# Macaron block on one core: output bias as a matmul, keys' parts on ScalarE and GpSimd, another order of the first unit's far maxima

**Trace summary.** The page is one execution under the profiler, slowest core; times in us unless marked ns, Lnnn a source line. Parts: engine busy times, 40 slices in busy tenths (PEclk is TensorE's granted clock), DMA queues, the critical chain, the costliest instruction groups (busy, mean ns, idle before and its releaser), DMA issues.

```text
span 494.7 us, 12407 instructions
## 1 busy us (share of the span) xinstructions
PE 448.5 (91%) x4464; PEld 223.0 (45%) x4464; DVE 434.7 (88%) x1123; ACT 388.9 (79%) x731; POOL 210.5 (43%) x435
## 2 busy tenths in 40 slices
PE   1989369889999999999999999999999999999485
PEld 1344032345454454554555545545555544443252
DVE  4877865997999999999999999999999899757965
ACT  1865224568999999999999999999999778799152
POOL 6930038794635435373443635544354522210020
PEclk9979655658999999999999999999999999999958
DMA  4002899979988896988989798798979720000002
GB/s 135 1 0 81 218 295 359 359 236 362 317 267 256 252 349 222 301 284 249 280 258 341 223 301 278 236 285 262 335 231 285 228 76 5 4 2 0 0 1 85
DMA packets 82069, 102.14 MB, mean 206 GB/s; under 512 B 4884, under 2 KB 77916, under 8 KB 82008
## 3 DMA queue, kind: packets, MB, share of 16 engines
q1 hardware_dynamic: 81216, 100.86, 65.5%
q10 hardware_dynamic: 792, 0.50, 0.4%
HBM read 61.52 MB, written 39.44 MB: 204 GB/s over the span
## 4 chain that ended last, share of the span: by engine, by line
PE 78%; DVE 11%; DMA 3%; issue 3%; POOL 3%; ACT 2%; SPq 0%; DVEq 0%; ACTq 0%; POOLq 0%
PE ps L1354 24%; PE ps L1340 14%; PE ps L1331 10%; PE ps L1314 10%; PE ps L1290 6%; PE ps L1222 4%; PE ps L1231 2%; DVE far_max L1096 2%; PE ps L1371 2%; PE ps L1198 2%; DVE bias L1006 1%; DVE norms L948 1%; PE ps L1240 1%; DMA bias<-in_x 1%; DMA q<-max_row 1%
## 5 line engine op out<-in xcount | busy, mean ns | idle before, releaser
L881 ACT ACTIVATE probs<-ps 128x512 f32<-128x512 f32 x512 | 266.9, 617 | 13.3 <-PE ps L1340 11.9
L1314 PE MATMUL ps<-k,q 48*128 48x512 bf16 (+3 forms) x704 | 181.1, 336 | 1.8 <-DVE near_max L1093 1.1
L1093 DVE CUSTOM_DVE_ANT_0 score_copy<-ps,bias 128x512 bf16<-128x512 f32 x256 | 166.4, 688 | 10.3 <-PE ps L1314 7.4
L1096 DVE TENSOR_REDUCE far_max<-ps 128x1 f32<-128x512 f32 x256 | 165.6, 683 | 5.8 <-PE ps L1314 5.8
L1354 PE MATMUL ps<-probs,v_all 128*32 128x512 f32 x1024 | 137.2, 608 | 1.5 <-ACT probs L881 1.5
L1340 PE MATMUL ps<-q,k 51*128 51x512 bf16 (+3 forms) x704 | 132.1, 322 | 0.3 <-ACT qe_stage L874 0.2
L1331 PE MATMUL ps<-ident,bias 64*128 64x64 f32 x1408 | 112.1, 228 | 0.2
L1331 PEld LDWEIGHTS ps<-ident,bias 64*128 64x128 f32 x1408 | 105.6, 140 | 14.6 <-ACT probs L881 7.2
L874 ACT COPY qe_stage<-ps 128x512 f32<-128x512 f32 x128 | 74.5, 592 | 29.6 <-PE ps L1290 23.8
L1314 PEld LDWEIGHTS ps<-k,q 48*128 48x128 bf16 x704 | 55.7, 95 | 34.5 <-DVE far_max L1096 15.0
L688 POOL TENSOR_SCALAR_AFFINE_SELECT bias<-bias 128x384 f32<-128x384 f32 (+1 forms) x64 | 37.1, 580 | 64.9 <-DMA bias<-qe_dram 64.8
(11 more groups left out here) (102 smaller groups left out, 377.8 us busy)
## 6 DMA issues: line engine op xcount, KB each, us to landing
bias<-qe_dram SPq DMA_DIRECT2D x64, 768.0 KB, 7.8
qe_dram<-qe_stage SPq DMA_DIRECT2D x64, 512.0 KB, 8.9
q<-q_rows SPq DMA_DIRECT2D x32, 192.0 KB, 8.2
k<-k_rows SPq DMA_DIRECT2D x28, 102.0 KB
bias<-in_x SPq DMA_DIRECT2D x2, 512.0 KB, 5.7
out<-bias SPq DMA_DIRECT2D x4, 256.0 KB, 2.5
q_rows<-bias SPq DMA_DIRECT2D x1, 768.0 KB, 3.6
q_rows<-late_rows SPq DMA_DIRECT2D x1, 768.0 KB, 11.3
```

The source lines that it names most:

```text
L881: act.activation(probs[:, 4 * (n % 2) + t, :], ps[:, from_bank, :], ACT.Exp).then_inc(t_freed, 1)
L1093: dve.tensor_tensor_reduce(score_copy[:, t, :], ps[:, from_bank, :], bias[:, s, h, qt, :], 1.0, -3.0e38, ALU.add, ALU.max, near_max[:, par ...
L1096: dve.tensor_reduce(far_max[:, par, tile:tile + 1], ps[:, from_bank, :], AX_X, ALU.max).then_inc(s_freed, 1)
L1314: yield pe.matmul(out, q_set[rows, s, h, P * qt:P * qt + P], keys, start=True, stop=True)
```

**Timings so far.**

- time, median of 3 runs (lowest, highest): 494.27 us (493.76, 495.20)
- profiled execution: its own time, its span: 496.51 us, 494.7 us
- mean granted clock: 0.923
- busy, TensorE / VectorE / ScalarE / GpSimd: 448.5 / 434.7 / 388.9 / 210.5 us
- chain that ended last, by engine: PE 78%, DVE 11%, DMA 3%, issue 3%, POOL 3%, ACT 2%
- GpSimd's two additions of the bias in the front (L648): from 21.57 us, 4.90 us together
- granted clock in 27-30, 30-36, 62-75, 100-112 us: 0.97, 0.50, 0.50, 0.50
- granted clock in 466-470, 470-479, 480-495 us: 1.00, 0.50 to 0.52, 0.84

**Reference program.**

```python
def ffn(x):                                   # M = 64 channels, INNER = 16 units each
    s = einsum('btd,dm->btm', x, Win) + bin_
    h = relu(s[..., None] * W1 + b1)
    g = einsum('btmh,mh->btm', h, W2) + b2
    return einsum('btm,md->btd', g, Wout) + bout

def attention(x):                             # 16 heads of 8, 4 groups of keys and values
    q, k, v = x @ Wq.T * (1/8)**0.5, x @ Wk.T, x @ Wv.T      # split into heads
    scores = q k^T + einsum('bhqd,kqd->bhqk', q, E[clip(k - q, -127, 127) + 127])
    return (softmax(scores) v) @ Wo.T

x = x + 0.5 * ffn(layernorm(x))
x = x + attention(layernorm(x))
x = x + 0.5 * ffn(layernorm(x))
```

**Modification.**

1. `residual` adds the feed-forward's output to x itself. The bias comes from TensorE: `out_bias` writes a product of a row of ones with the bias row into the output banks, and `widen` accumulates on it. GpSimd's `x_biased_of` (four of them) and the halving of the bias are gone.
2. The first batch's keys are split by ScalarE (the two casts) and GpSimd (the two differences) in place of VectorE. VectorE splits the queries before it puts `e_rows` together.
3. The first load of queries is issued from ScalarE's queue. `ACT_FIRST` goes from 11 to 8: three more of the second feed-forward's relus are made after the first projections, and three fewer TensorE units are summed before them.
4. Behind the first eight stagings, TensorE's list alternates one far score and one `qe`, with the second batch's four projections among them; ScalarE's list follows.
5. The last feed-forward uses other banks, so that `out_bias(2)` and `out_bias(3)` stand ahead of `transposes(5)`.

```diff
-ACT_FIRST = 11
+ACT_FIRST = 8
-        bout = sb("bout", [P, D], F32)
+        bout = sb("bout", [1, D], F32)
+        one_row = sb("one_row", [1, P], F32)
-        FFN_S, FFN_HIDDEN = (2, 6, 6, 2), (3, 7, 5, 3)
-        FFN_OUT = ((0, 1), (4, 1), (4, 6), (0, 1))
+        FFN_S, FFN_HIDDEN = (2, 6, 6, 2), (3, 7, 5, 5)
+        FFN_OUT = ((0, 1), (4, 1), (4, 6), (7, 3))
# SyncE
-            load_q(0)
-            load_q(1)
+            load_q(sp, 1)
# GpSimd
-            pool.tensor_scalar(bout[:], bout[:], 0.5, None, ALU.mult).then_inc(bout_halved, 1)
-            for b in range(B):
-                pool.wait_ge(x_loaded[b], 16)
-                x_biased_of(b, x_in[b])
+            pool.memset(one_row[:], 1.0).then_inc(one_row_ready, 1)
...
+            pool.wait_ge(k_split_step, 1)
+            pool.tensor_tensor(k_rest[0], k32[0], k_split[0][:, 0, :], ALU.subtract).then_inc(k_split_step, 1)
+            pool.wait_ge(k_split_step, 3)
+            pool.tensor_tensor(k_split[0][:, 2, :], k_rest[0], k_split[0][:, 1, :], ALU.subtract).then_inc(k_split_step, 1)
             for quarter in range(4):
                 keep_last(0, quarter)
...
             rstd_of(4)
-            x_biased_of(0, x1[:, 0:QT, :])
             rstd_of(5)
-            pool.wait_ge(xn_ready, 6 * QT)
-            x_biased_of(1, x1[:, QT:2 * QT, :])
# ScalarE
             scale_q(0)
             shift_k(0)
-            relus(1, ACT_ORDER[1][ACT_FIRST:])
+            act.wait_ge(k_shifted, 2)
+            act.copy(k_split[0][:, 0, :], k32[0]).then_inc(k_split_step, 1)
+            relus(1, ACT_ORDER[1][ACT_FIRST:ACT_FIRST + 4])
+            act.wait_ge(k_split_step, 2)
+            act.copy(k_split[0][:, 1, :], k_rest[0]).then_inc(k_split_step, 1)
+            relus(1, ACT_ORDER[1][ACT_FIRST + 4:])
+            load_q(act, 0)
...
-            for j in range(8, Q_FIRST):
-                stage_qe(j)
-            scale_q(1)
-            shift_k(1)
+            for j in range(8, 13):
+                stage_qe(j)
+            scale_q(1, [0])
+            stage_qe(13)
+            scale_q(1, [1])
+            stage_qe(14)
+            shift_k(1, [0])
+            stage_qe(15)
+            shift_k(1, [1])
# VectorE
-            def residual(r, dst):
-                b = r % B
-                dve.wait_ge(x_biased_ready, r + 1)
+            def residual(r, src, dst):
                 ...
-                                             in1=flat(x_biased[b][:, 4 * c:4 * c + 4, :]),
+                                             in1=flat(src[:, 4 * c:4 * c + 4, :]),
...
+            dve.wait_ge(q_scaled, 2)
+            split_q()
             dve.wait_ge(e_step, 6)
             ... # e_rows
-            dve.wait_ge(q_scaled, 2)
-            split(q_split, q32, q_rest, q_split_step)
-            dve.wait_ge(k_shifted, 2)
-            dve.wait_ge(v_in_psum, 1)
-            split(k_split, k32, k_rest, k_split_step)
             hidden_sum(1)
# TensorE
+            def out_bias(r):
+                pe.wait_ge(bout_loaded, 16)
+                pe.wait_ge(one_row_ready, 1)
+                for t in range(QT):
+                    pe.matmul(ps[:, FFN_OUT[r][t // 4], P * (t % 4):P * (t % 4) + P], one_row[:], bout[:],
+                              start=(t % 4 == 0), stop=False, skip_group_check=True)
             def widen(r):
...
-                                     g_t[b][rows, P * (t % 4):P * (t % 4) + P], wout[rows, :], start=True, stop=True)
+                                     g_t[b][rows, P * (t % 4):P * (t % 4) + P], wout[rows, :], start=False, stop=True,
+                                     skip_group_check=True)
...
             bottleneck(1)
+            out_bias(0)
             widen(0)
             hidden_sum(1, range(PE_FIRST))
...
             for j in range(8):
                 qe(j)
+            out_bias(1)
             widen(1)
             for i in range(3):
                 far(i)
             transposes(3)
-            for j in range(8, 12):
-                qe(j)
-            for i in range(3, 6):
-                far(i)
-            for j in range(12, Q_FIRST):
-                qe(j)
-            for i in range(6, 9):
-                far(i)
+            for i in range(4):
+                far(3 + i)
+                qe(8 + i)
             project_q(1, [0])
+            far(7)
+            qe(12)
+            far(8)
+            project_q(1, [1])
             far(9)
+            qe(13)
             far(10)
-            project_q(1, [1])
+            project_k(1, [0])
             far(11)
+            qe(14)
             far(12)
-            project_k(1, [0])
+            project_k(1, [1])
             far(13)
+            qe(15)
             far(14)
-            project_k(1, [1])
             far(15)
...
+            out_bias(2)
+            pe.wait_ge(x2_ready, 2)
+            out_bias(3)
             transposes(5)
             bottleneck(3)
             widen(2)
```

More of the change, by code:

```diff
@@ L335, in macaron_attention @@
         x_in = [tiles(0), tiles(2)]
-        xn, xn_t, x_biased = [tiles(1), None], [part(1, T), None], [tiles(1), tiles(2)]
+        xn, xn_t, spare = [tiles(1), None], [part(1, T), None], [tiles(1), tiles(2)]
         xn[1], xn_t[1] = tiles(2), part(2, T)
@@ L361, in macaron_attention @@
         q_rest = [flat_of(x_in[0]), part(2, T)]
-        k32 = [v[0:2 * G * HD, :] for v in (flat_of(x_biased[0]), part(2, T))]
-        k_rest = [v[0:2 * G * HD, :] for v in xn_t]
+        k32 = [v[0:2 * G * HD, :] for v in (flat_of(spare[0]), part(2, T))]
+        k_rest = [v[0:2 * G * HD, :] for v in (flat_of(spare[1]), xn_t[1])]
         x_loaded = [sem(f"x_loaded{c}") for c in range(2)]
@@ L375, in macaron_attention @@
         diag_ready = sem("diag_ready")
-        bout_halved = sem("bout_halved")
+        one_row_ready = sem("one_row_ready")
         e_step = sem("e_step")
@@ L388, in macaron_attention @@
         xnt_by_dve = sem("xnt_by_dve")
-        x_biased_ready = sem("x_biased_ready")
         s_in_psum = sem("s_in_psum")
@@ L462, in flat, with load_q @@
             return v.rearrange("p t d -> p (t d)")
+        def load_q(eng, u):
+            if u >= QSETS:
+                eng.wait_ge(t_filled, T_DONE[u - QSETS])
+            if u == 0:
+                eng.wait_ge(q_stored, PARTS_STORED)
+            if u == QT:
+                eng.wait_ge(q_stored, 2 * PARTS_STORED)
+            s = u % QSETS
+            for base in (0, HB):
+                eng.dma_start(q_set[base:base + KS, s, :, :], q_rows[u // QT, :, 2 * (u % QT):2 * (u % QT) + 2, :]
+                              ).then_inc(q_loaded[s], 16)
         block = ctx.enter_context(nc.Block())
@@ L498, in store_k @@
                 sp.dma_start(dst, src).then_inc(k_stored, 16)
[L500 to L508, removed]
             def load_k(group, half):
@@ L566, in _ @@
                 store_qe(1, quarter)
-            load_q(2)
-            load_q(3)
+            load_q(sp, 2)
+            load_q(sp, 3)
             sp.wait_ge(g_ready, 2)
@@ L585, in _ @@
             load_k(1, 1)
-            load_q(4)
+            load_q(sp, 4)
             sp.wait_ge(x_new, 4)
@@ L600, in _ @@
                 if 1 <= v and v + 4 < UNITS:
-                    load_q(v + 4)
+                    load_q(sp, v + 4)
                 if 1 <= v and v + 2 < UNITS:
@@ L644, in rstd_of @@
                                        ).then_inc(rstd_ready, 1)
-            def x_biased_of(b, src):
-                bout_all = bout[:].rearrange("p (o d) -> p o d", o=1).broadcast_to([P, QT, D])
-                pool.tensor_tensor(x_biased[b], src, bout_all, ALU.add).then_inc(x_biased_ready, 1)
             rstd_of(0)
@@ L656, in _ @@
                 pool.tensor_scalar(w2_diag[:, j, :], ident[:], w2_c[:, j:j + 1], None, ALU.mult).then_inc(diag_ready, 1)
-            pool.wait_ge(bout_loaded, 16)
-            pool.tensor_scalar(bout[:], bout[:], 0.5, None, ALU.mult).then_inc(bout_halved, 1)
-            pool.wait_ge(bout_halved, 1)
-            for b in range(B):
-                pool.wait_ge(x_loaded[b], 16)
-                x_biased_of(b, x_in[b])
+            pool.memset(one_row[:], 1.0).then_inc(one_row_ready, 1)
             pool.wait_ge(rows_loaded, 16)
@@ L823, in relus, with scale_q @@
                                    scale=w1_c[:, j:j + 1]).then_inc(done, 1)
-            def scale_q(b):
-                for c in range(2):
+            def scale_q(b, some=range(2)):
+                for c in some:
                     act.wait_ge(q_in_psum, 2 * b + c + 1)
@@ L829, in scale_q, with shift_k @@
                             ).then_inc(q_scaled, 1)
-            def shift_k(b):
-                for c in range(2):
+            def shift_k(b, some=range(2)):
+                for c in some:
                     act.wait_ge(k_in_psum, 2 * b + c + 1)
@@ L848, in _ @@
             act.dma_start(w_chan[:], w_channels).then_inc(channels_loaded, 16)
```

(20 more changed lines are left out.)

**After the run.** The kernel now needs 1.8% more time.

| | before | changed |
|---|---|---|
| time, median | 494.74 us (4 runs, 493.76 to 495.70) | 503.76 us (4 runs, 502.23 to 506.20) |
| ratio to before, 95% interval | | 1.0176 [1.0139, 1.0213] |
| profiled execution: own time, span | 496.51, 494.7 us | 506.20, 504.1 us |
| mean granted clock of the span | 0.923 | 0.914 |

What follows compares the result with a forecast made beforehand. The prediction placed the effect in the front and tail, chains of dependent steps, with the steady slots keeping their work. Front 3.0 - 2.7 + 1.0 = 1.3, tail 1.7: 494.3 - 1.3 - 1.7 = 491.3 us, range 488.3 to 494.6.

Steps and rivals of the forecast that it cites:

- VectorE's sums speed up without GpSimd's additions: Front: without GpSimd's bias additions VectorE's last three sums finish early, so the total comes about 2 us sooner.
- The first residual comes 1.5 us sooner, and the first projections 3 us: Front, full clock: first residual about 1.5 us sooner; three fewer units ahead of `transposes(2)` bring first projections another 1.5.
- The first load of queries is issued at 50.6, 3 us sooner: Front: ScalarE, also casting keys, issues this load at about 50.6 in place of 53.57; counted as 3.0 us gained.
- `out_bias(1)` gives 2.7 us back: Front: it stands right ahead of `widen(1)`, whose input is long ready, at half clock; a loss of 2.7 us.
- The alternating order starts the second projections 2 us sooner, worth 1 us: Front: alternating far scores and stagings starts them about 2 us sooner; TensorE nearly full at half clock, so 1 us.
- The tail gives 1.7 us, if the filled idle time keeps the clock up: Tail: last two `out_bias` fill TensorE's idle time ahead of `transposes(5)`; clock kept up, last total comes 1.7 us sooner.
- The strongest way to slower: Clock stays half around `out_bias(0)`, key split holds ScalarE back, tail's clock falls: about 497 us; slower over 0.3% at 0.11.

**Why the prediction was wrong.**

The prediction was 491.3 us, 3 us faster; measured were 503.76 against 494.74 us, a ratio of 1.0176 [1.0139, 1.0213].

**The main cause** is that the last four of the eight second stagings (ScalarE's copies of the queries' products with E, which SyncE then stores) were placed behind the second batch's projections (three of them on ScalarE), in a kernel in which the output bias on TensorE already made this stretch late. With the old order put back and all else changed the kernel took 496.39 us, 7.4 less; with only those stagings moved ahead of the projections, 498.20, 5.6 less. The new order put alone into the kernel before cost 5.5 us (500.60).

**The output bias on TensorE is the second cause, and the two feed on each other.** Without it the changed kernel took 496.12 us, 7.6 less. With both undone it took 493.86, 9.9 less. So undoing one of them gives 7.4 to 7.6 us while the other is there, and only 2.3 to 2.5 us once it is gone. Why they don't add was argued and not isolated: the bias makes the stagings late, and the new order hands that on to everything behind them.

**The loss takes two routes**, and the traces don't part them fully. They are measured here at the tenth weighing (the tenth group of eight products of probs with v_all), which began at 137.74 us before and at 145.58 after.

- *SyncE's queue.* It works in order. The last two stores of those stagings were issued at 82.91 and 88.63 us, after ScalarE had made them, where before all four were out by 79.15, and the loads behind them waited too. The DMA engines' busy share fell from 1.05 to 0.51 in 75 to 90 us. With the lists of TensorE and ScalarE as changed, and only two stores moved behind independent loads in SyncE's queue, the share was 1.01 and the kernel took 499.92 us, 3.8 less, or 1.3 to 4.0 less between runs of about the same mean clock.
- *TensorE's clock.* The chain that ended last runs from TensorE's projection of the second batch's values to GpSimd, which waits for it. GpSimd could go on at 94.30 us in place of 89.77, 4.53 us of the 7.84. TensorE did all of the second batch's projections at a granted clock of 0.50, where before it had come back to 1.00 at 84 us. The four runs of the changed kernel had mean clocks of 0.914 to 0.925, the ten with the old order put back 0.923 to 0.935. At 0.925 the changed kernel took 502.23 us, the one with the old order 499.01, and the kernel before 495.20 to 497.12, so at that clock 5 to 7 of the 9 us are left.

Step by step:

- *VectorE's sums speed up without GpSimd's additions.* Right: three took 2.46 us in place of 4.44. By the Trainium skill, page "SBUF — State Buffer", section "Who interferes with whom", a VectorE instruction with two inputs in SBUF contends with a GpSimd instruction that reads SBUF; the two traces agree. The total of the hidden units, though, came only 0.9 us sooner, at 27.90, as TensorE's units ended at 27.86 and not at 26.85; with the same front, in the trace with SyncE's queue reordered, it came at 26.91, the forecast 2 us sooner. And beside the keys' differences, now on GpSimd, two other instructions of VectorE took longer: VectorE's first step of `e_rows` took 2.15 us in place of 0.29, and a maximum with zero 2.23 in place of 0.43.
- *The first residual comes 1.5 us sooner, and the first projections 3 us.* Wrong: its last part began at 33.50 us in place of 32.77, and the projections at 42.01 in place of 42.63. `out_bias(0)` took 2.05 us at full clock, where 1.71 was counted, and the clock fell at 31 us. The gain that was forecast hangs on the clock: with the same front and a clock of 1.00 up to 39.6 us, in the trace with SyncE's queue reordered, the projections began at 39.59 us, 3.0 sooner than before; but with the front of the kernel before and a clock of 1.00 they began at 39.66.
- *The first load of queries is issued at 50.6, 3 us sooner.* Right: 50.91.
- *`out_bias(1)` gives 2.7 us back.* The step was right and its size too small: 3.77 us. The last part of the second batch's first residual began 0.9 us later (66.40 against 65.50), where 0.3 sooner was forecast.
- *The alternating order starts the second projections 2 us sooner, worth 1 us.* This step is the one that failed. They did start 2.2 us sooner (76.64 against 78.80), but the term counted only TensorE, and left out what waits for the stagings: the stores, and the queue behind them. And although they started sooner, TensorE ended them 4.5 us later, with its clock at half all the way. In place of a gain of 1 us stood a loss of 7.4 us: that is what the kernel gained when only the old order was put back.
- *The tail gives 1.7 us, if the filled idle time keeps the clock up.* It did not: from the product of at_t and Wo to the end there were 30.89 us, before 30.47. The clock was at 0.50 for the transposes although TensorE was busy 4.27 us with the bias's products right ahead of them. In the other three traces with these products this part took 29.27 to 30.63 us, and in the four without them 30.47 to 31.76; with 128 rows in the bias's product in place of one it took 28.91. So filling the idle time gained about 1 us on average, and in the changed kernel's own trace nothing.

The strongest way to slower was put at 497 us, and named clock, ScalarE and tail. The time lay 7 us above it: neither case had a price for what waits behind the moved stagings.

**What stays open.** The reordered queue gave back 3.8 of the 7.4 us that the order cost. The rest lies between the last pair of bias loads, which still had to wait until 91 us, and TensorE's clock. It stayed at 0.50 from 59 to 116 us in the changed kernel's trace, which is the slowest of its four runs, while each of the other eight traces shows 1.00 for 4 to 7 us somewhere between 74 and 93 us, those with the same order too. Whether the clock stayed down because of the new list, of the bias, or by the run was not settled.

**What to carry to other kernels.**

When an operation is moved back in one engine's list, follow its result to the queue that takes it: an in-order queue holds back everything behind it, and the row to look for is the one whose issues stretch out (here 4.40 to 12.92 us). Idle DMA time that equals the delay doesn't show that the DMA engines caused it, since any delay with the same work looks like that. Follow the chain that ended last, reorder only the queue, and compare runs of one mean clock. Cheap-looking products put right ahead of a step whose input is ready cost their full time at the clock of that moment (here 3.77 us). And undo two changes one by one and together: here each alone gave back 7.4 to 7.6 us, and both 9.9.

**What the runs showed of the hardware.**

- **The clock of a busy TensorE.** In the changed kernel TensorE was busy 11.00 of 11 us from 30 to 41 us by the profile, at a mean clock of 0.69: it fell to 0.50 at 31 us, right behind the bias's products of one row. It did so in three of the four traces with one-row products and the first `widen` behind them; in the fourth it fell only at about 40 us, and in the one trace with 128 rows at 41. In the traces without these products it was 1.00 three times, and 0.70 in the kernel before, where it fell behind 1.86 us of idle time. But one of the three at 1.00 has the front of the kernel before, with 1.89 us of idle time at the same place. So kernels with one list of work up to there showed both levels, and the fall can't be put down to the one-row products. The Trainium skill, page "TensorE: Matmul & The Clock Gate", section "What's actually happening", has the clock follow how busy TensorE has been recently; the profile's busy share alone doesn't bear that out here, as the 11.00 us above show.
- **The price of a bias product.** Sixteen passes of 128 columns took 2.05 us at full clock and 3.77 us at half, more than a `widen` of as many passes over 64 rows, 1.71 and 3.00. The number of rows made no difference: with 128 rows they took 2.05 us at full clock and 3.78 at half. The 32 passes of the tail took 3.74 us with 128 rows, and 3.83 with one row in the two traces whose clock was 1.0 there (4.27 in the changed kernel's, at 0.87).
